# The low halves of a kernel's weights move from GpSimd to VectorE

## The chip, the cores and the metric

The kernel runs on one Trainium2 chip, on all 8 cores. Each core computes 4 of the 32 batches with all the weights; the cores don't talk to each other. The metric is the device time of the slowest core in microseconds. Engines are named as in the profile: PE (TensorE), DVE (VectorE), ACT (ScalarE), POOL (GpSimd), SP (the engine that only issues the transfers here).

## The reference

The input x has 32 batches of 64 tokens with 512 features, the context 32 batches of 512 tokens with 256 features. Three layers add to x one after the other, each on a layer-normalized x:

```python
x = x + xattn(layernorm(x), ctx, ctx)     # softmax((xn Wq + bq)(ctx Wk + bk)^T) (ctx Wv + bv)
x = x + attn(layernorm(x))                # q, k, v layer-normalized; phi = tanh(. Wf + bf) + 1;
                                          # keys weighted by a softmax of a mean query;
                                          # num / den, layernorm a, h = a + gelu(a W1 + b1) W2 + b2, plus its input
x = x + ffn(layernorm(x))                 # gate = 8 Sinkhorn rounds of x gate_w over 8 experts,
                                          # the best tokens of each expert times its 512x512 matrix
```

All is float32, with MLP width 2048, 16 heads of 32, and 8 experts.

## The kernel before

**Split float32.** PE multiplies in fp32r, a rounded form. To keep float32 accuracy each operand is held as a high half (the rounded value) and a low half (what the rounding lost), and three products are summed: high by high, weight high by data low, weight low by data high (`PARTS` = (0,0), (0,1), (1,0), first index the weight). The weights come as 38 units of 128 x 1024 that are treated so (numbers 0 to 37), and 8 more (the halves of the four gathered experts) are used whole, without a split. For each unit u: SP loads it into `stage[u % 6]`; ACT copies it, rounded, into `ring[u % 6]` (`highs`, L429, semaphore `hi_split`); then either POOL or DVE subtracts the high half from the staged value and writes the low half (`low`, L299, semaphores `lo_pool` and `lo_dve`); then PE uses both. SP may load unit u only when the low half of unit u - 6 is made, ACT may write its high half only when PE is done with unit u - 6.

**Units.** 0 to 3 are the cross attention's weights, 4 and 5 Wq, 6 and 7 Wk, 8 and 9 Wv, 10 and 11 the query feature map, 12 and 13 that of the keys, 14 to 29 the MLP in the order w1 0, w1 1, w1 2, w1 3, w2 0, w1 4, w2 1 and so on, 30 to 37 the four dense experts, two each.

**Who makes a low half.** `POOL_UNITS` (L71) holds the numbers that POOL makes; DVE makes the others: 1, 7, 12, 13, 18, 19, 21, 22, 24, 25, 27, 28, 31 and 35. Each engine runs its program in order. At chosen places stands `lows(n)`: make all low halves up to unit n that are this engine's and not yet made; each waits for its high half. PE waits for a low half by `wait_low(u)`, which counts how many units up to u belong to the same engine (L270).

**Order of the work.** The 256 tokens of a core are two tiles of 128. All engines' orders are written out by hand. In the attention stage PE forms q, k, v of tile 0 and 1 in turn (`projection`, each two units of six 512-column matmuls: four with the high weights, two with the low ones); DVE takes the statistics (`stats`), subtracts the mean and multiplies the gain (`centre`, L627), and then scales and shifts (`scale`, L633), for which POOL has computed the inverse deviation in two small operations (`rsqrt`, L363 and L365). PE transposes the result, ACT makes its high half (L442) and DVE its low half (`low_halves`, L640). Then follow query features (`stationary`, L995: 8 matmuls with the high weights first), the probe's scores (L762 to L775), the tanh features plus one (L787), values times scores (L800), keys by values (L1176), numerators by queries (L1187), the normalization of o (L627, L633), and `early_product` (L1221), two MLP units that tile 0 begins early. `keep_clock` puts ten idle matmuls in front of the transposes of o. In the MLP DVE makes, for each w1 unit, the two halves of the gelu output (L866, L867) and then `lows(U_W1[u] + 6)`. After it `x2(t)` adds the result, normalizes (L621) and PE transposes y; then `gate_logits(1)` (L1269) waits for y's low half, and the dense experts run with a Sinkhorn round between every few matmuls (L892 to L896, PE's part L1290).

POOL besides: all `rsqrt`, one residual addition (`add_norm`, L379), gain and shift of v (L405, L407: four operations of 128 x 512), and the residual addition of o (L416).

The functions that the change touches, with the lines of the profile:

Of the kernel before, what the change touches and what calls it, by code (L numbers as in the profile page):

```python
# [40 lines left out]
U_EXP = U_MLP + 2 * MLP_UNITS  # L41
# [4 lines left out]
U_GATHERED = U_EXP + 2 * DENSE  # L46
# [21 lines left out]
QUADS = 4  # L68

POOL_UNITS = {0, 2, 3, 4, 5, 6, 8, 9, 10, 11, 14, 15, 16, 17} | {u for u in range(20, U_EXP) if u % 3 == 2} | {30, 32, 33, 34, 36, 37}  # L71

def build(nc, d, out):
# [11 lines left out]
    with ctx:  # L86
# [123 lines left out]
        def bank(k):  # L210
            return banks[:, k, :]
# [58 lines left out]
        def wait_low(eng, u):  # L270

            on_pool = u in POOL_UNITS
            eng.wait_ge(lo_pool if on_pool else lo_dve, len([v for v in range(u + 1) if (v in POOL_UNITS) == on_pool]))

# [4 lines left out]
        def wait_tile(eng, n, t):  # L279

            if t == 0:
                eng.wait_ge(tile0_mm, NTH[n])
            else:
                eng.wait_ge(unit_mm, LAST_UNIT[n] + 1)
# [14 lines left out]
        def low(eng, u):  # L299

            eng.wait_ge(hi_split, u + 1)
            return eng.tensor_tensor(ring[:, u % RING, 1, :], stage[:, u % STAGES, :],  # L302
                                     ring[:, u % RING, 0, :].bitcast(fp32), ALU.subtract)
# [48 lines left out]
        def _(pool):  # L352
# [17 lines left out]
            def lows(upto):  # L370
                for u in range(done[0], upto + 1):
                    if u in POOL_UNITS:
                        low(pool, u).then_inc(lo_pool, 1)
# [221 lines left out]
        def _(dve):  # L595
# [13 lines left out]
            def lows(upto):  # L609
                for u in range(done[0], min(upto + 1, U_GATHERED)):  # L610
                    if u not in POOL_UNITS:
                        low(dve, u).then_inc(lo_dve, 1)
                done[0] = max(done[0], upto + 1)
# [30 lines left out]
            def norm_low(n, t):  # L644
                low_halves(xT, t, XT_BANKS[n][t], xT_hi, XT_NTH[n] * T + t, xT_lo)
# [19 lines left out]
            for t in range(T):  # L665
                dve.tensor_reduce(s0[:, t:t + 1], bank(S0_BANKS[t])[:, 0:2], AX, ALU.add).then_inc(s0_ready, 1)
            dve.wait_ge(s0_ready, T)
            for t in range(T):

                dve.wait_ge(sc_mm, t + 1)  # L670
                after(edge(dve.tensor_reduce(amax[:, t, 0:1], bank(6 + t), AX, ALU.max)))
                after(edge(dve.tensor_tensor(amax[:, t, 1:2], amax[:, t, 0:1], s0[:, t:t + 1], ALU.add)))
                dve.tensor_tensor(abias[:, t:t + 1], s0[:, t:t + 1], amax[:, t, 1:2], ALU.subtract)\
                    .then_inc(abias_ready, 1)
# [23 lines left out]
            dve.wait_ge(norm_ready["x1"], 1)  # L698
            dve.tensor_tensor(res[:, 0, :], bank(4), xn[:, 0, :], ALU.add).then_inc(xn_added[0], 1)
            norm_low("x1", 0)  # L700
            wait_tile(dve, "x_v", 1)
            dve.tensor_tensor(res[:, 1, :], bank(5), res[:, 1, :], ALU.add).then_inc(x1_ready, 1)
            dve.wait_ge(x1_ready, 1)
            stats("x1", 1, res[:, 1, :])
            norm("x1", 1, xn[:, 1, :], res[:, 1, :])
            lows(7)

            def project(n, t):

                wait_tile(dve, n, t)  # L710
                stats(n, t, bank(PROJ_BANK[n] + t))
# [3 lines left out]
            def queries(t):  # L715
                scale("q", t, qn[:, t, :], "betaq", centre("q", t, qn[:, t, :], bank(2 + t), "gq"))
# [13 lines left out]
            def keys_low(t):  # L730
                low_halves(kT, t, 2 + t, KT_hi, t, KT_lo)

            project("q", 0)
            dve.wait_ge(in_rows, 16)
            norm_low("x1", 1)
            queries(0)
            project("k", 0)
            keys(0)
            project("q", 1)
            queries_low(0)  # L740
            queries(1)
            project("k", 1)
            keys_low(0)
            keys(1)
            lows(12)
            queries_low(1)
            project("v", 0)
            values(0)
            keys_low(1)
            project("v", 1)  # L750

            dve.wait_ge(zeroed, 1)
# [50 lines left out]
            def blocks(t):  # L803

                for bt in range(BPT):
                    b = t * BPT + bt
                    if bt == 0:
                        dve.wait_ge(kv_mm, BPT * (t + 1))
                    else:
                        dve.wait_ge(kv_block, HC * (t + 1))  # L810
                    halves = banks[:, 2 * b:2 * b + 2, 0:2 * KVW].rearrange("p a (k w) -> p a k w", k=2)
                    first = 0 if bt == 0 else P
                    v = edge(dve.tensor_tensor(
                        kv[:, b, :, first:KVW].rearrange("p (a k) w -> p a k w", a=2), halves[:, :, :, first:KVW],
                        c["block_mask"][:, first:KVW].unsqueeze(1).unsqueeze(1).broadcast_to([P, 2, 2, KVW - first]), ALU.mult))
                    after(max(v, s0_done))
                    dve.tensor_tensor(kv[:, b, :, P:KVW], kv[:, b, :, P:KVW], s0kv[:, b], ALU.add).then_inc(kv_ready, 1)
# [23 lines left out]
            feature_map(1)  # L841
            blocks(0)
            blocks(1)

            ratios = attended(0, inverses(0, denominators(0)))
            after(ratios)
# [591 lines left out]
```

## Time and profile before

| what | value |
|---|---|
| median of 3 runs | 198.44 us (198.36 to 206.71) |
| profiled execution: span of the slowest core (core 4) | 197.2 us |
| spans of the eight cores | 193.6 to 197.2 us |
| busy PE / DVE / ACT / POOL on core 4 | 170.1 / 131.5 / 74.6 / 81.5 us |
| low halves on POOL | 24, 58.5 us |
| low halves on DVE | 14, 22.2 us |

### The profile page before, as it was taken

How to read it: one execution, taken by the hardware profiler on the slowest of the kernel's cores; microseconds unless marked ns; L12 is line 12 of the kernel's file. 1: busy time of each engine (PE TensorE's matmuls, PEld its weight loads, DVE VectorE, ACT ScalarE, POOL GpSimd, SP SyncE). 2: the span in 40 equal slices, each digit the busy share in tenths (PEclk: the TensorE clock that was granted, in tenths of full speed). 3: DMA queues.
4: the chain of work that ended last, by engine and by line, in shares of the span. 5: the costliest groups of instructions: out<-in, count | busy, mean ns of one | idle time of the engine just before them, and what ended most of it. 6: DMA issues, size and time to landing. Idle time of an engine off the chain costs nothing.

```text
span 197.2 us, 2581 instructions; the slowest of 8 cores (193.6 to 197.2 us)
## 1 busy us (share of the span) xinstructions
PE 170.1 (86%) x963; PEld 131.7 (67%) x964; DVE 131.5 (67%) x238; ACT 74.6 (38%) x132; POOL 81.5 (41%) x66
## 2 busy tenths in 40 slices
PE   7649999999987699639998999999996699399993
PEld 2249945468765586339657999999875488287742
DVE  2357133376999968994688489674475755846984
ACT  2081138744334434306113793445534134111210
POOL 1355040594666249990258045044537601700000
PEclk9856999999999999985589999999999999969998
DMA  6899999988532333063003533699985360000002
GB/s 124 264 330 337 330 322 343 321 293 257 188 110 106 114 102 106 0 195 124 3 2 106 213 99 117 232 283 325 324 268 171 103 209 7 0 0 0 0 0 106
DMA packets 8379, 32.22 MB, mean 163 GB/s; under 512 B 1064, under 2 KB 1448, under 8 KB 7856
## 3 DMA queue, kind: packets, MB, share of 16 engines
q1 hardware_dynamic: 8368, 32.07, 50.5%
q8 instruction: 7, 0.11, 0.2%
q14 instruction: 4, 0.03, 0.1%
HBM read 31.54 MB, written 0.52 MB: 163 GB/s over the span
## 4 chain that ended last, share of the span: by engine, by line
PE 45%; DVE 28%; DMA 15%; POOL 6%; issue 3%; ACT 1%; SPq 1%; DVEq 0%; POOLq 0%
PE banks L1016 23%; DMA stage<-in_weights 13%; PE banks L995 9%; DVE area L633 6%; DVE area L621 3%; PE banks L1176 3%; DVE area L787 3%; PE banks L970 2%; DMA res<-in_x 2%; PE banks L1221 2%; PE banks L1335 2%; DVE ring L302 1%; POOL ring L302 1%; DVE area L627 1%; DVE gates L893 1%
## 5 line engine op out<-in xcount | busy, mean ns | idle before, releaser
L302 POOL TENSOR_TENSOR ring<-stage,ring 128x1024 fp32r<-128x1024 f32 x24 | 58.5, 2448 | 54.5 <-ACT ring L435 54.5
L435 ACT CAST ring<-stage 128x1024 fp32r<-128x1024 f32 x38 | 39.1, 1055 | 17.0 <-DMA stage<-in_weights 12.5
L1016 PE MATMUL banks<-ring,xT 128*128 128x512 f32 x168 | 44.9, 413 | 0.0
L1016 PEld LDWEIGHTS banks<-ring,xT 128*128 128x128 f32 x168 | 31.0, 194 | 7.4 <-issue 1.4
L995 PE MATMUL banks<-xT,ring 128*128 128x256 f32 x192 | 26.8, 303 | 2.7 <-ACT xT L442 2.7
L995 PEld LDWEIGHTS banks<-xT,ring 128*128 128x128 f32 x192 | 26.4, 212 | 3.8 <-ACT ring L435 3.5
L302 DVE TENSOR_TENSOR ring<-stage,ring 128x1024 fp32r<-128x1024 f32 x14 | 22.2, 1594 | 2.0 <-ACT ring L435 1.9
L1016 PE MATMUL banks<-ring,gT 128*128 128x512 f32 x96 | 23.0, 392 | 0.0
L1016 PEld LDWEIGHTS banks<-ring,gT 128*128 128x128 f32 x96 | 17.6, 188 | 3.4
L442 ACT CAST xT<-banks 128x256 fp32r<-128x256 f32 x16 | 5.1, 377 | 19.9 <-PE banks L970 19.9
L970 PE MATMUL banks<-cst,area 128*128 128x128 f32 x32 | 5.2, 285 | 7.6 <-DVE area L633 4.0
L567 ACT ACTIVATE area<-banks,cols 128x256 f32<-128x256 f32 x16 | 6.7, 475 | 12.4 <-PE banks L995 12.1
L580 ACT COPY area<-banks 128x512 f32<-128x512 f32 x7 | 4.1, 589 | 19.3 <-PE banks L1016 19.3
L640 DVE TENSOR_TENSOR xT<-banks,xT 128x256 fp32r<-128x256 f32 x16 | 5.9, 417 | 8.1 <-ACT xT L442 8.1
L966 PE MATMUL banks<-idle 128*128 128x512 bf16 x25 | 10.0, 563 | 1.5 <-DVE idle L647 1.2
L866 DVE CAST gT<-area 128x512 fp32r<-128x512 f32 x8 | 5.0, 623 | 9.4 <-ACT area L567 9.4
L970 PEld LDWEIGHTS banks<-cst,area 128*128 128x128 f32 x32 | 3.4, 140 | 10.3 <-DVE area L633 5.8
L995 PE MATMUL banks<-qT,ring 128*128 128x256 f32 x72 | 9.5, 287 | 0.3 <-DVE qT L640 0.3
L995 PEld LDWEIGHTS banks<-qT,ring 128*128 128x128 f32 x72 | 8.9, 191 | 0.6 <-DVE qT L640 0.5
L1176 PE MATMUL banks<-area 64*128 64x132 f32 x32 | 5.2, 443 | 3.9 <-DVE area L801 3.9
L1176 PEld LDWEIGHTS banks<-area 64*128 64x128 f32 x32 | 5.0, 327 | 4.3 <-issue 4.3
L966 PEld LDWEIGHTS banks<-idle 128*128 128x128 bf16 x26 | 3.3, 132 | 6.6 <-issue 5.3
(186 smaller groups left out, 245.5 us busy)
## 6 DMA issues: line engine op xcount, KB each, us to landing
stage<-in_weights SPq DMA_DIRECT2D x42, 512.0 KB, 5.5
area<-in_ctxT SPq DMA_DIRECT2D x1, 2048.0 KB, 15.4
area<-in_ctx SPq DMA_DIRECT2D x2, 1024.0 KB, 19.4
rows<-in_rows SPq DMA_DIRECT2D x1, 2048.0 KB, 28.2
rows<-in_weights SPq DMA_DIRECT2D x4, 512.0 KB, 8.8
res<-in_x SPq DMA_DIRECT2D x2, 256.0 KB, 3.4
cst<-in_consts SPq DMA_DIRECT2D x1, 469.5 KB, 19.1
out<-res SPq DMA_DIRECT2D x1, 256.0 KB, 2.2
```

Source lines behind the costliest of these rows:

```text
L302: return eng.tensor_tensor(ring[:, u % RING, 1, :], stage[:, u % STAGES, :], ring[:, u % RING, 0, :].bitcast(fp32), ALU.subtract)
L435: act.copy(ring[:, u % RING, 0, :], stage[:, u % STAGES, :]).then_inc(hi_split, 1)
L567: ins = act.activation(g32[:, u % 2, o, :], bank(H1_BANKS[u % 4])[:, o * TOK:(o + 1) * TOK], ACT.Gelu, bias=b1c[:, f:f + 1])
L621: dve.tensor_scalar(out_, in_, mv[n][:, t, 0:1], rstd[n][:, t:t + 1], ALU.subtract, ALU.mult)\
L633: dve.scalar_tensor_tensor(out_, out_, rstd[n][:, t:t + 1], row[shift], ALU.mult, ALU.add)\
L640: dve.tensor_tensor(dst[:, 1, 2 * i:2 * i + 2, tile_cols(t)], split(bank(bk), DC)[:, 2 * i:2 * i + 2, :], dst[:, 0, 2 * i:2 * i + 2, tile_ ...
L787: dve.tensor_scalar(pqT[:, 2 * u:2 * u + 2, :], pqT[:, 2 * u:2 * u + 2, :], 1.0, None, ALU.add)\
L966: pe.matmul(bank(bk), idle[:, 0:P], idle[:, :], start=True, stop=True)
L970: ins = pe.transpose(bank(bk)[:, k * P:(k + 1) * P], in_(k), ident)
L995: ins = pe.matmul(outs[o], ring[:, u % RING, w, at:at + P], x[:, l, k, :], start=(done[o] == 0), stop=(done[o] == len(PARTS) * DC - 1))
L1016: ins = pe.matmul(out_, x(l, k), ring[:, u % RING, w, k * D:(k + 1) * D], start=(first and k == 0 and n == 0), stop=(last and k == 1 and n ...
L1176: ins = pe.matmul(bank(2 * b + k // 2)[:, (k % 2) * KVW:(k % 2 + 1) * KVW], pk[bt * NQ:(bt + 1) * NQ, t, k * P:(k + 1) * P], sv[bt * NQ:(b ...
```

## The change

POOL keeps two units, 36 and 37 (`U_GATHERED` is 38). DVE makes the other 36, at new places in its order.

```diff
-POOL_UNITS = {0, 2, 3, 4, 5, 6, 8, 9, 10, 11, 14, 15, 16, 17} | {u for u in range(20, U_EXP) if u % 3 == 2} | {30, 32, 33, 34, 36, 37}
+POOL_UNITS = frozenset({U_GATHERED - 2, U_GATHERED - 1})
...
             dve.wait_ge(s0_ready, T)
+            lows(3)
             for t in range(T):
...
             norm_low("x1", 0)
+            lows(4)
             wait_tile(dve, "x_v", 1)
...
             norm("x1", 1, xn[:, 1, :], res[:, 1, :])
-            lows(7)
+            lows(5)
...
             project("q", 0)
+            lows(6)
             dve.wait_ge(in_rows, 16)
             norm_low("x1", 1)
             queries(0)
+            lows(7)
             project("k", 0)
             keys(0)
             project("q", 1)
             queries_low(0)
             queries(1)
+            lows(8)
             project("k", 1)
             keys_low(0)
             keys(1)
-            lows(12)
+            lows(9)
             queries_low(1)
             project("v", 0)
             values(0)
             keys_low(1)
+            lows(11)
             project("v", 1)
...
             blocks(1)
+            lows(15)
 
             ratios = attended(0, inverses(0, denominators(0)))
```

`lows(2)`, `lows(13)`, `lows(19)`, the ones in the MLP and `lows(U_EXP + 5)` stay where they are in DVE's order, but now make every unit up to their number: `lows(13)` units 12 and 13, `lows(19)` units 16 to 19, `lows(U_EXP + 5)` units 32 to 35. POOL's own `lows` calls stay and find nothing to do but units 36 and 37.

## Rows read from the trace of the kernel before

**Rows 1.** The page: span, busy time of each engine, and the chain that ended last.
```profile
span 197.2 us, 2581 instructions; the slowest of 8 cores (193.6 to 197.2 us)
...
PE 170.1 (86%) x963; PEld 131.7 (67%) x964; DVE 131.5 (67%) x238; ACT 74.6 (38%) x132; POOL 81.5 (41%) x66
...
PE 45%; DVE 28%; DMA 15%; POOL 6%; issue 3%; ACT 1%; SPq 1%; DVEq 0%; POOLq 0%
```

**Rows 2.** Windows, core 4: window, length, busy PE, PEld, DVE, ACT, POOL, clock, DMA, GB/s.
```profile
47.50:62.00 14.50, 12.58 (x61) 9.54 (x60) 13.20 (x19) 5.74 (x10) 9.47 (x9) 1.00 0.42 135
62.00:74.00 12.00, 10.37 (x81) 8.68 (x79) 10.03 (x18) 5.78 (x11) 5.23 (x8) 1.00 0.39 126
...
110.60:144.30 33.70, 33.70 (x217) 30.78 (x217) 22.92 (x23) 18.71 (x29) 12.44 (x5) 1.00 0.73 243
...
87.26:100.30 13.04, 12.71 (x73) 9.88 (x75) 8.65 (x24) 4.16 (x10) 2.60 (x3) 0.50 0.25 79
...
171.60:175.60 4.00, 4.00 (x13) 3.29 (x14) 1.71 (x9) 0.00 (x0) 0.00 (x0) 0.58 0.00 0
```

**Rows 3.** The ring tile's low halves by engine: ns minimum, median, maximum; first and last start.
```profile
L302 POOL TENSOR_TENSOR ring<-stage,ring x24: 2337/2404/2712, 11.6 to 169.2; 128x1024 fp32r<-128x1024 f32 x24
...
L302 DVE TENSOR_TENSOR ring<-stage,ring x14: 1210/1220/3430, 13.6 to 157.5; 128x1024 fp32r<-128x1024 f32 x14
```

**Rows 4.** Timeline, 43 to 56 us: start, duration, instruction, idle before and its releaser.
```profile
43.23 4.39 PE L1016 MATMUL banks<-ring,xT 128*128 128x512 f32 x18
...
45.55 0.55 DVE L621 TENSOR_SCALAR xn<-res,mv_x,rstd_x 128x512 f32<-128x512 f32 x1 [1.00 <-POOL rstd_x L365]
...
46.02 1.22 DVE L302 TENSOR_TENSOR ring<-stage,ring 128x1024 fp32r<-128x1024 f32 x1
47.15 0.69 DVE L616 BATCH_NORM_STATS2 bn_q<-banks 128x6 f32<-128x512 f32 x1
...
48.09 0.65 ACT L442 CAST xT<-banks 128x256 fp32r<-128x256 f32 x2 [1.07 <-PE banks L970]
...
53.70 2.40 POOL L302 TENSOR_TENSOR ring<-stage,ring 128x1024 fp32r<-128x1024 f32 x1
53.83 2.81 DVE L633 SCALAR_TENSOR_TENSOR area<-area,rstd_k,rows 128x512 f32<-128x512 f32 x1 [0.28 <-POOL rstd_k L365]
```

**Rows 5.** Timeline, 67 to 106 us.
```profile
67.54 5.62 PE L995 MATMUL banks<-qT,ring 128*128 128x256 f32 x44 [0.34 <-DVE qT L640]
...
73.45 1.27 POOL L379 TENSOR_TENSOR res<-res,xn 128x512 f32<-128x512 f32 x1
...
81.22 5.08 DVE L787 TENSOR_SCALAR area<-area 128x512 f32<-128x512 f32 x2
...
87.26 5.24 PE L1176 MATMUL banks<-area 64*128 64x132 f32 x32 [3.90 <-DVE area L801]
...
94.50 0.17 DVE L824 TENSOR_SCALAR den<-banks 128x16 f32<-128x16 f32 x1 [0.76 <-PE banks L1187]
...
98.32 0.75 DVE L633 SCALAR_TENSOR_TENSOR area<-area,rstd_o,rows 128x512 f32<-128x512 f32 x1 [0.83 <-POOL rstd_o L365]
...
105.17 0.66 PE L970 MATMUL banks<-cst,area 128*128 128x128 f32 x4 [0.82 <-DVE area L633]
```

**Rows 6.** Timeline, PE, 149 to 172 us.
```profile
149.60 0.66 PE L970 MATMUL banks<-cst,area 128*128 128x128 f32 x4 [1.91 <-DVE area L621]
...
160.20 0.95 PE L1269 MATMUL banks<-gw_pair,xT 128*128 128x16 f32 x8
...
171.60 0.40 PE L1290 MATMUL banks<-gates,cst 128*128 128x16 f32 x2 [3.19 <-DVE gates L896]
```

**Rows 7.** Cores: span and mean granted clock of core 2.
```profile
core 2: 194.8 us, clock 0.956
```

**Rows 8.** Timeline of core 2, PE, at 101 us.
```profile
101.36 5.60 PE L1221 MATMUL banks<-ring,xT 128*128 128x256 f32 x32
```

**Rows 9.** Waits of SP's queue: total us, times, longest.
```profile
SPq L312 <- POOL ring L302: 83.9, 18, 15.7
```

## The prediction

> **What bounds the kernel now.** I read the head of the page, the group lines and the cores first, then walked the timeline of the slowest core. The span is 197.2 us and the chain that ended last is 45% PE, 28% DVE, 15% DMA, 6% POOL [rows 1]. The median of the runs shown is 198.44 us, so 1.24 us lie around the profiled span; I make the sum on the span and carry it to the median as a difference. No engine bounds the whole. Up to about 43 us the stages also wait for arriving weights (the chain's DMA share), from 110 to 144 us PE is never idle [rows 2], and between them lies the attention stage, where DVE is busy 13.2 of 14.5 us and 10.0 of 12.0 us while the PE clock stays at its upper level, 2.4 GHz (1.00) [rows 2]. That is where the change puts most of its work, so that stretch decides.
>
> The prices: a low half costs POOL 2.40 us and DVE 1.22 us (medians; DVE's maximum is 3.43) [rows 3]. DVE's next instruction starts 1.13 us after such a one [rows 4]; I use 1.13 for spacing and 1.22 where somebody waits for the result. The 24 POOL ones fill 58.5 of its 81.5 busy us [rows 1, 3]. After the change 22 of them move, 22 x 1.13 = 24.9 us for DVE, whose busy time is 131.5 us.
>
> **What DVE gets back.** Where a POOL operation on SBUF runs beside them, some DVE instructions stretch. The scale of a normalized tile (L633) takes 0.75 us alone [rows 5] and 2.81 us when a POOL low half started 0.13 us before it; DVE is released only when POOL is done [rows 4]. The two additions of L787 take 5.08 us beside two POOL low halves, where L621, the same engine operation at the same size, takes 0.55 us [rows 4, 5]. Over 48 to 106 us I count, by the same comparison, 0.9 + 2.1 + 1.2 + 1.8 us on the scales of q and k, 2.1 on that of o, 4.0 on L787: 12 us, of which the chain sees only a part. The page "SBUF — State Buffer" of the Trainium skill (Who interferes with whom) calls the port pair of the two engines an exclusive lock that the first to start holds for its whole instruction; by that, too, these stalls vanish when POOL is quiet, but POOL's own four multiplications and additions (L405, L407) stay and still block. The 2.81 us agree with it.
>
> **Front, 0 to 43 us: nothing.** Low halves 0 to 3 on DVE end within 1 us of when they ended on POOL, in slack: PE needs the first only after 16 matmuls. They cost nothing; without the cover it would be at most 1 us. The DMAs of units 6 and 7 are issued up to 1 us later into a queue that is full until 45 us. I bound this stretch at -0.3 to +1.0.
>
> **Projections, 43 to 73 us.** Here a low half is no longer made as soon as its high half is there, but at its place in DVE's order, and PE, which reads four high-half matmuls (0.244 us each, 4.39/18 [rows 4]) of a unit before the low ones, must wait.
> Low 4 comes at 43.95, in time. It pushes the second tile's statistics by 1.13, less 0.3 that POOL now answers sooner, so its norm, now at 45.55 [rows 4], ends 47.0. Low 5 stands behind that norm: 48.15, wanted by PE at 45.5. Stall 2.65.
> Low 6 stands behind the statistics of q, which wait for PE's product at 48.8: ready 50.85, wanted at 49.65. Stall 1.2.
> Low 7 stands behind norm_low of the second tile and both halves of queries(0). PE transposes at 51.4, ScalarE needs until 52.75 (0.65 us for its pair of copies, [rows 4]), DVE 0.65 + 1.45, low 7: 56.1, wanted at 52.85. Stall 3.3.
> Low 8 (64.9) is met. Low 9 stands behind statistics, keys_low and keys(1): 69.05, wanted at 66.4. Stall 2.65. Low 10, behind queries_low(1), values(0) and keys_low(1): 76.65, wanted at 74.3 after 8 high matmuls. Stall 2.35. With 16 + 24 matmuls of some 0.12 us more (5.62 us for 44 [rows 5]) the query features end at 81.4. They end at 73.16 now [rows 5]. So PE is 8.2 us later: 12.15 us of new stalls, less the waits of 0.6 to 1.3 us that PE had for scales and earlier starts of DVE.
>
> **Scores, 73 to 87 us: most of it comes back.** DVE's low 12 and 13 follow values(1) at 80.3 and alternate with POOL's add_norm (1.27 us [rows 5]) and its four L405/L407 operations of 1.3 us. The last of these ends at 88.0 to 88.5, and the small score operations (L772 to L775) are held between them as now; the scores are ready at 88.5, 0.5 us before the L787 that starts behind them, and L787 starts at 81.22 now [rows 5]: 7.5 later. But then L787 costs 1.1 us instead of 5.08. The first weighted values are ready and PE starts L1176 at 90.9 instead of 87.26 [rows 5]: 3.6 later.
> Here the clock enters. Now PE is idle 3.9 us before L1176 and its clock is at 0.50, the lower level of 1.2 GHz, from 87.26 to 100.3 [rows 2]; L1176 takes 5.24 us for 32 matmuls. After the change PE works almost without a pause from 76.7 to 90.9, so I take the upper level there, and 2.6 us for L1176.
>
> **To the second transposes of o.** The last blocks end at 94.85, and lows(15), 14 and 15 on DVE, stands in front of the denominators: they start at 97.1 against 94.50 [rows 5], 2.6 later. The scale of o, tile 1, loses its POOL neighbour, low 17: 2.81, the pattern of [rows 4], becomes 0.75 [rows 5]. So the transposes that start at 105.17 [rows 5] start at 105.7. Sum up to here: +0.55. If the clock is low in L1176 all the same, 2.5 more.
>
> **The MLP, 110 to 144 us: nothing.** DVE has per pair of units 1.1 us of g and two low halves, 3.4 us, in 5.6 us of PE. Each is wanted five units after it can be made, some 14 us. The DMA of a unit now waits for DVE's low half of the unit six before it, instead of POOL's; the same cover hides that. Without it, each late low half would cost up to 1.2 us.
>
> **The last normalization, 144 to 160 us.** POOL's low 32 and 33 stretch the norm of tile 0 by 2.0 us beyond its 0.55 [rows 4], as they do to each L787, and PE, which waits 1.91 us before the transposes at 149.60 [rows 6], waits for nothing: -1.95. Tile 1 likewise gets its norm at 153.6, before PE is there (154.1). But DVE then makes low 32 to 35 in front of norm_low, four by 1.13, and the gate logits wait: 153.65 + 4.5 + 0.5 = 158.7, against 160.20 [rows 6]. What is late next is thus DVE. Together -1.5, not -3.6.
>
> **Sinkhorn and the rest: nothing.** Low 36 and 37 stay on POOL, follow the same high halves, and hold DVE as now: PE waits 3.19 [rows 6], then the lower clock (0.58 [rows 2]).
>
> **The sum without new clock losses:** 0.0 + 0.55 + 0.0 - 1.5 + 0.0 = -0.95, or 197.5 us against 198.44.
>
> **The clock in the new stalls.** Between 45.5 and 56.1 us PE stands 7.15 us and works 3.5. In the trace a wait of 3.19 us [rows 6] was followed by a clock of 0.58 for 4 us, and the one of 3.9 us by 0.50 [rows 2]. No row shows this pattern before a 512-column product; from the nearest I expect the lower level from about 56 us. Then the 12 matmuls of the second q tile take 5.9 us instead of 2.95, the transposes and copies behind them a little longer: +3.6, and DVE is on that path. Bounds: 0 (the clock stays) and 6 (the next projection at the lower level too, less 1.4 us of slack there). I take 3.6, nearest to the row with 3.19 us. A second place is the wait for o, 98.2 to 101.6, after which 32 matmuls of L1221 can take 1.5 us more (5.60 on core 2, whose clock is down there [rows 8], against 32 x 0.128 = 4.1 [rows 5]), up to 3 with the transposes.
> The page "TensorE: Matmul & The Clock Gate" of the Trainium skill (Part 1) calls 1.2 GHz the default, which activity lifts; by it the new stalls lead to the forecast below, and the trace agrees where its longest waits stand.
>
> **Forecast:** 198.44 - 0.95 + 3.6 = 201.1 us; I say 201.0. Own range 199 to 203.
>
> **Rivals.**
> (a) The clock holds in the new stalls: 197.5 us. For it: between 62 and 74 us the clock holds at 1.00 on this core with waits of 1.3 us [rows 2]. Against it: the waits are now two and a half times that. Chance 0.22.
> (b) DVE becomes the bound of the attention stage more than I count, ending slower. The mechanism: the clock is low in the projections and again at L1176 or o, so neither the 2.5 us of the score stage nor the upper level of the early products comes: 201.0 + 2.5 + 1.5 = 205. It decides from the point where PE's idle share before 60 us pulls the clock down and V's and FQ's products do not restore it before 87. For it: eight cores draw, and the slowest counts (core 2 has 194.8 [rows 7], core 4 197.2 [rows 1]). Chance 0.28.
> (c) Contention is the real bound: freed of POOL, DVE also hands its tiles earlier than my row-by-row walk says, PE's stalls are half as long (-4), and the clock stays: 193.5. For it: the 12 us counted above, and 83.9 us of waits of the DMA queue for POOL's low halves [rows 9]. Against: those waits end at loads nobody needs yet, and the order of DVE is fixed. Chance 0.08. The page "GPSIMD Engine Reference" of the Trainium skill (4.1 Engine selection) would have it so: elementwise work belongs on VectorE, GpSimd being about half as fast at two inputs; the trace agrees on that ratio, 2.40 to 1.22 us.
> (d) The lows stay late but POOL hardly fills the gap, i.e. the change moves nothing: excluded, since 22 of 24 units leave its set.
> The forecast keeps 0.42. Of these, faster by over 2% (under 194.5; 2% is about what a measurement of this kernel can tell from no change) comes from (c): 0.08; slower (over 202.4) from (b) and the upper edge of the forecast: 0.28 + 0.05; the rest 0.59. Range: from 196 to 206, which leaves out (c) and the tail of (b).
>
> **What the changed kernel's profile would show.** DVE's low halves at 1.21 to 1.22 us each, 36 of them, POOL's busy time near 27 us. PE waiting on DVE ring L302 five times between 45 and 77 us, 2 to 3 us each. L787 at about 1.1 us for two, the scale of o at 0.75. FQ ending near 81 us, L1176 starting near 91 (94 with the clock loss). A granted clock under 1 between 55 and 65 us: this step is the least sure. Gate logits waiting for norm_low of y behind low 35. I am wrong if PE takes its low halves without waiting, or if the stretch from 110 to 144 us is no longer free of waits.

## The result, and the profile of the changed kernel

The changed kernel took 202.81, 204.31, 205.78 and 213.79 us (median 205.05), the kernel before 198.36, 198.44, 203.92 and 206.71 us (median 201.18). In some executions the cores of half the chip run for long stretches at a granted clock near 0.81, which makes them longer whatever the kernel; the ratio and every comparison below leave such executions and cores out, and of the kernel before 198.36, 198.44, 199.20 and 199.34 us remain. So it is 204.31 against 198.40 us, a ratio of 1.030, 95% interval 1.020 to 1.040. The changed kernel is slower. The forecast was 201.0 us against 198.44, a ratio of 1.013, below that interval.

The profiled execution took 202.81 us, with a span of 199.9 us on core 7. Three differences of the kernels must be kept apart: +5.9 us between the medians of whole runs, +2.7 us between the slowest cores of the two profiled executions (199.9 against 197.2), and +4.0 us between the means of their eight cores. The account below explains the last, which repeats: the mean of the eight spans is 198.6, 198.8 and 199.4 us in the three runs of the changed kernel, 194.6, 194.4 and 194.5 in three of the kernel before. Around the slowest core's span lay 1.24 us in the profiled run before and lie 2.1 to 2.9 us in the three runs of the changed kernel; but two further runs of the kernel before have 1.8 and 2.7 us there too, so this part varies from run to run and cannot be put down to the change.

The head of the page, the busy times and the chain, against [rows 1]:

```profile
span 199.8 us, 2582 instructions; the slowest of 8 cores (196.8 to 199.9 us)
...
PE 172.8 (86%) x964; PEld 133.0 (67%) x964; DVE 132.1 (66%) x260; ACT 74.2 (37%) x132; POOL 29.2 (15%) x44
...
PE 57%; DVE 27%; issue 4%; DMA 3%; POOL 3%; ACT 3%; SPq 1%; DVEq 0%; ACTq 0%; POOLq 0%
```

The low halves by engine, against [rows 3]:

```profile
L302 POOL TENSOR_TENSOR ring<-stage,ring x2: 2344/2365/2386, 168.3 to 170.6; 128x1024 fp32r<-128x1024 f32 x2
...
L302 DVE TENSOR_TENSOR ring<-stage,ring x36: 1192/1219/2296, 11.4 to 156.4; 128x1024 fp32r<-128x1024 f32 x36
```

DVE makes 22 more low halves and its busy time is 0.6 us longer (131.5 to 132.1): nearly all that it took on, 22 at 1.22, it got back from instructions that no longer stretch beside POOL. A larger load of DVE is thus not what makes the kernel slower; early_lows below tests it. The chain has gone from DMA (15% to 3%) to PE (45% to 57%). What PE waits for (releaser: total us, times, longest):

```profile
PE banks L1023 <- DVE ring L302: 8.2, 4, 2.8
PE banks L1297 <- DVE gates L903: 3.2, 1, 3.2
PE banks L977 <- DVE area L633: 2.9, 2, 2.7
PE banks L1002 <- DVE ring L302: 2.4, 1, 2.4
PE banks L1276 <- DVE xT L640: 2.3, 1, 2.3
```

(Behind the edits the lines are 7 higher: L1016 is L1023, L1290 is L1297; L787 is L793.) The 10.6 us in which PE waits for a low half are new: the kernel before has no such wait among those of 0.3 us and more. The timeline of core 7 where they begin, against [rows 4]:

```profile
43.42 2.93 PE L1023 MATMUL banks<-ring,xT 128*128 128x512 f32 x6 [2.55 <-DVE ring L302]
...
46.76 1.22 PE L1023 MATMUL banks<-ring,xT 128*128 128x512 f32 x2 [0.41 <-DVE ring L302]
...
51.07 0.75 DVE L633 SCALAR_TENSOR_TENSOR area<-area,rstd_q,rows 128x512 f32<-128x512 f32 x1
...
51.74 1.22 DVE L302 TENSOR_TENSOR ring<-stage,ring 128x1024 fp32r<-128x1024 f32 x1
...
53.01 5.07 PE L1023 MATMUL banks<-ring,xT 128*128 128x512 f32 x14 [2.84 <-DVE ring L302]
```

The third wait ends 0.05 us after the low half at 51.74 does, which stood behind statistics, scale and transposed halves in DVE's order. The scale itself took 0.75 us, not 2.81 [rows 4]. Then the feature maps, scores and o, against [rows 5]:

```profile
67.26 0.73 PE L1023 MATMUL banks<-ring,xT 128*128 128x512 f32 x2 [2.37 <-DVE ring L302]
...
74.98 5.04 PE L1002 MATMUL banks<-qT,ring 128*128 128x256 f32 x40 [2.39 <-DVE ring L302]
...
86.78 0.75 DVE L793 TENSOR_SCALAR area<-area 128x512 f32<-128x512 f32 x2
...
88.85 2.94 PE L1183 MATMUL banks<-area 64*128 64x132 f32 x32
...
95.23 0.17 DVE L830 TENSOR_SCALAR den<-banks 128x16 f32<-128x16 f32 x1
...
102.89 1.27 POOL L416 TENSOR_TENSOR res<-res,area 128x512 f32<-128x512 f32 x1
...
103.03 1.68 DVE L633 SCALAR_TENSOR_TENSOR area<-area,rstd_o,rows 128x512 f32<-128x512 f32 x1 [0.83 <-POOL rstd_o L365]
...
104.77 0.65 PE L977 MATMUL banks<-cst,area 128*128 128x128 f32 x4 [0.15 <-DVE area L633]
```

L793 takes 0.75 us for both instead of 5.08, and the keys-by-values product 2.94 us without a wait, instead of 3.90 us of waiting and 5.24 of work. And the end, against [rows 6]:

```profile
147.17 0.65 PE L977 MATMUL banks<-cst,area 128*128 128x128 f32 x4
...
153.04 4.62 DVE L302 TENSOR_TENSOR ring<-stage,ring 128x1024 fp32r<-128x1024 f32 x4
...
157.58 0.75 DVE L640 TENSOR_TENSOR xT<-banks,xT 128x256 fp32r<-128x256 f32 x2
...
158.39 1.48 PE L1276 MATMUL banks<-gw_pair,xT 128*128 128x16 f32 x8 [2.31 <-DVE xT L640]
...
161.43 2.91 PE L1023 MATMUL banks<-ring,xT 128*128 128x512 f32 x6
...
168.28 4.68 POOL L302 TENSOR_TENSOR ring<-stage,ring 128x1024 fp32r<-128x1024 f32 x2 [15.74 <-ACT ring L435]
...
168.70 2.00 DVE L900 TENSOR_TENSOR gates<-gates,col_inv 128x16 f32<-128x16 f32 x1
...
173.05 0.61 PE L1297 MATMUL banks<-gates,cst 128*128 128x16 f32 x2 [3.19 <-DVE gates L903]
...
176.48 2.91 PE L1023 MATMUL banks<-ring,xT 128*128 128x512 f32 x6
```

The wait of 1.91 us before y's transposes is gone; a new one of 2.31 us, behind four low halves in a row, stands before the second gate logits. The windows of core 7 (columns as in [rows 2]):

```profile
44.00:52.00 8.00, 5.76 (x16) 3.83 (x14) 4.34 (x8) 1.66 (x4) 1.67 (x2) 0.65 0.44 141
...
58.00:99.00 41.00, 34.00 (x226) 25.51 (x224) 34.33 (x68) 17.89 (x35) 12.67 (x15) 1.00 0.32 99
...
104.00:158.00 54.00, 51.92 (x325) 46.26 (x324) 38.84 (x53) 27.08 (x44) 3.28 (x7) 1.00 0.66 209
158.00:164.00 6.00, 5.61 (x19) 4.84 (x20) 1.64 (x9) 0.59 (x1) 0.00 (x0) 0.57 0.66 229
172.00:179.00 7.00, 5.95 (x16) 4.89 (x17) 2.88 (x11) 0.00 (x0) 0.96 (x1) 0.54 0.00 0
```

In three of these windows PE's clock is low: in the early stalls (0.65), behind the gate logits (0.57: six matmuls take 2.91 us instead of 1.64), and behind the 3.19 us wait (0.54). It is low again from 53.0 to 56.4 us, also in the early stalls, and from 100.8 to 104.2 us, outside these windows. The kernel before has only the fall behind the 3.19 us wait at this end of the program (0.58, [rows 6] and [rows 2]), and there it ends at 175.6 us after 3.4 us, where core 7 now stays low from 172.5 to 179.3 us. A low clock does not show as a wait; that is why the table of waits above explains less than the whole.

### The profile page after: what moved, and what is told of

It is laid out like the page before. It is cut to its first block, busy times and chain, and to the rows that moved or that the text cites. A ratio compares the mean times of both kernels' runs of the same rounds, so it can differ in the third digit from the quotient of the medians.

```text
span 199.8 us, 2582 instructions; the slowest of 8 cores (196.8 to 199.9 us)
## 1 busy us (share of the span) xinstructions
PE 172.8 (86%) x964; PEld 133.0 (67%) x964; DVE 132.1 (66%) x260; ACT 74.2 (37%) x132; POOL 29.2 (15%) x44
## 4 chain that ended last, share of the span: by engine, by line
PE 57%; DVE 27%; issue 4%; DMA 3%; POOL 3%; ACT 3%; SPq 1%; DVEq 0%; ACTq 0%; POOLq 0%
PE banks L1023 29%; PE banks L1002 14%; DVE ring L302 10%; DMA stage<-in_weights 3%; PE banks L977 3%; DVE area L633 2%; PE banks L1228 2%; PE banks L1342 2%; PE banks L1105 1%; DVE area L627 1%; DVE gates L900 1%; ACT ring L435 1%; DVE xT L640 1%; DVE gates L903 1%; PE banks L1331 1%
## 5 line engine op out<-in xcount | busy, mean ns | idle before, releaser
L1023 PE MATMUL banks<-ring,xT 128*128 128x512 f32 x168 | 53.3, 465 | 8.2 <-DVE ring L302 8.2
L1023 PEld LDWEIGHTS banks<-ring,xT 128*128 128x128 f32 x168 | 35.1, 223 | 19.3 <-DVE ring L302 10.9
L302 DVE TENSOR_TENSOR ring<-stage,ring 128x1024 fp32r<-128x1024 f32 x36 | 44.0, 1258 | 0.6 <-ACT ring L435 0.6
L1002 PE MATMUL banks<-xT,ring 128*128 128x256 f32 x192 | 25.6, 295 | 2.3 <-ACT xT L442 2.3
L1002 PEld LDWEIGHTS banks<-xT,ring 128*128 128x128 f32 x192 | 25.2, 203 | 3.0 <-ACT ring L435 2.7
L1023 PE MATMUL banks<-ring,gT 128*128 128x512 f32 x96 | 23.0, 391 | 0.0
L1023 PEld LDWEIGHTS banks<-ring,gT 128*128 128x128 f32 x96 | 17.6, 188 | 3.4
L873 DVE CAST gT<-area 128x512 fp32r<-128x512 f32 x8 | 3.4, 426 | 8.7 <-ACT area L567 8.7
L973 PE MATMUL banks<-idle 128*128 128x512 bf16 x26 | 8.1, 464 | 1.2 <-DVE idle L647 1.2
L1228 PE MATMUL banks<-ring,xT 128*128 128x256 f32 x48 | 7.8, 330 | 0.0
L1228 PEld LDWEIGHTS banks<-ring,xT 128*128 128x128 f32 x48 | 7.4, 236 | 0.4 <-issue 0.4
L977 PEld LDWEIGHTS banks<-cst,area 128*128 128x128 f32 x32 | 4.0, 147 | 4.5 <-DVE area L633 3.5
L899 DVE RECIPROCAL col_inv<-banks 128x16 f32<-128x16 f32 x8 | 2.1, 258 | 7.2 <-PE banks L1297 7.2
```

What stands on the lines that cost most here:

```text
L973: pe.matmul(bank(bk), idle[:, 0:P], idle[:, :], start=True, stop=True)
L977: ins = pe.transpose(bank(bk)[:, k * P:(k + 1) * P], in_(k), ident)
L1002: ins = pe.matmul(outs[o], ring[:, u % RING, w, at:at + P], x[:, l, k, :], start=(done[o] == 0), stop=(done[o] == len(PARTS) * DC - 1))
L1023: ins = pe.matmul(out_, x(l, k), ring[:, u % RING, w, k * D:(k + 1) * D], start=(first and k == 0 and n == 0), stop=(last and k == 1 and n ...
L1228: ins = pe.matmul(bank(EARLY_BANK[u, t])[:, 0:256], xT[:, l, k, tile_cols(t)], ring[:, U_W1[u] % RING, w, k * 256:(k + 1) * 256], start=(( ...
```

## The experiments

To compare whole programs I cut each core's PE timeline at the same instructions: start = first q product; A to the probe's product (L1151 before: projections and feature maps); B to keys by values; C to the transposes of early h1; D to the first gate logits; E to the second gate logits; F to the transposed gates (the dense experts with the Sinkhorn rounds); G to the end. Means over the cores of one profiled execution each, in us; "cores" says how many count:

```
kernel           cores  start   A      B      C      D      E     F      G     span
before             8    40.27  30.06  13.98  22.77  42.63  8.03  19.12  17.71  194.56
after              8    39.28  40.56   8.82  20.29  40.60  8.64  22.93  17.43  198.56
y_first            8    38.82  40.84   8.82  20.28  40.60  6.37  23.11  17.67  196.53
only_proj          8    40.06  41.79  14.74  22.08  42.63  8.05  19.52  17.50  206.36
only_experts       8    39.90  31.33  16.88  22.64  40.61  8.64  21.82  17.43  199.24
only_14_17         6    40.82  31.07  11.05  20.95  43.03  8.04  19.00  17.48  191.43
experts_on_pool    4    38.58  42.15   8.75  20.27  42.94  8.04  19.12  17.90  197.75
early_lows         8    39.60  29.76  11.86  20.80  40.60  8.64  22.04  17.65  190.94
sink_dve           8    38.99  41.80   8.76  20.27  40.59  8.64  17.08  17.45  193.60
mix                6    39.68  30.26  10.19  21.14  43.33  8.21  15.42  17.46  185.68
pool_32_33         8    39.60  41.83   8.87  20.28  42.64  6.37  20.46  17.43  197.47
pool_34            8    38.62  42.62   8.64  20.28  40.60  9.53  19.48  17.44  197.22
all_dve_best       8    39.35  29.80  11.91  20.63  40.60  6.37  16.91  17.46  183.04
mix_best           8    39.37  30.05  10.43  21.20  40.60  6.37  16.72  17.41  182.15
```

B to E repeat within 0.1 us from core to core where the clock does; A and F scatter with it. After less before: start -1.0, A +10.5, B -5.2, C -2.5, D -2.0, E +0.6, F +3.8, G -0.3, in all +4.0. Two pieces need a cause: A, and F, where the change leaves the low halves of the stage alone.

F can be taken apart by what the clock does in it. On cores where it does not fall F is 17.9 to 18.1 us (cores 2 and 5 before, 0 and 3 of pool_34). A short fall behind the 3.19 us wait makes it 19.5, a long one, as on core 7 above, 20.7 to 21.0, and a fall behind the second gate logits adds 1.6 if short and 3.1 if long. Added up over the cores, an estimate: of the +3.8 us of F, 2.5 are the new fall behind the gate logits (8 of 8 cores, none before), and 1.3 are the old fall, which is long on 6 cores and short on one where it was short on 6.

**y_first.** The wait before the second gate logits is taken away by order alone.

```diff
 x2(1)
-lows(U_EXP + 5)
+lows(U_EXP + 3)
 norm_low("y", 1)
+lows(U_EXP + 5)
```

> The changed kernel, with DVE making the low halves of y's second tile after low 33 and before low 34 and 35, instead of behind all of low 32 to 35. Theory A (the loss that was not forecast: PE waits 2.3 us for y's low half before the second gate logits, and this wait brings the clock down in the expert stage): that wait falls from 2.31 us to under 0.4, the stretch from the second gate logits to the transposed gates goes from about 24 us back to about 19.6 us on most cores, and the time is within 1% of the kernel before (ratio 0.99 to 1.01). Theory B (the clock falls in the expert stage for a reason that lies further ahead, or by chance): the wait is gone, but the stretch stays at 22 to 24 us and the ratio stays at 1.015 to 1.03.

Measured: 203.62 and 203.84 us, against 199.20 and 199.34 for before beside it; the 95% interval of the ratio, 1.000 to 1.032, settles nothing, but the stages do. E falls from 8.64 to 6.37, by the wait. F stays at 23.1, and the clock still falls behind the gate logits, on 7 of 8 cores, though shorter than in the changed kernel. Core 2:

```profile
156.30 0.48 PE L1298 MATMUL banks<-gates,cst 128*128 128x16 f32 x2 [0.72 <-DVE gates L896]
156.63 2.91 PE L1024 MATMUL banks<-ring,xT 128*128 128x512 f32 x6
...
104.00:153.00 49.00, 49.00 (x308) 44.03 (x307) 34.63 (x47) 26.16 (x42) 1.58 (x4) 1.00 0.67 216
156.60:159.50 2.90, 2.90 (x9) 2.33 (x9) 0.94 (x5) 0.00 (x0) 0.00 (x0) 0.50 0.89 319
```

For 49 us PE does not pause once; 3 us later comes one wait of 0.72 us, and then a clock of 0.50. So the 2.3 us wait is not needed for the fall, and the theory that it brings the clock down does not hold.

**only_proj, only_experts, only_14_17.** Each gives one group of units to DVE and leaves the others on POOL, with the changed places of `lows`. `BEFORE` is short for the set of the kernel before.

```diff
-POOL_UNITS = frozenset({U_GATHERED - 2, U_GATHERED - 1})
+POOL_UNITS = BEFORE - {4, 5, 6, 8, 9, 10, 11}     # only_proj
+POOL_UNITS = BEFORE - {30, 32, 33, 34}            # only_experts
+POOL_UNITS = BEFORE - {14, 15, 16, 17}            # only_14_17
```

> The kernel before with only low 4, 5, 6, 8, 9, 10 and 11 moved to DVE, at the changed kernel's places. The prediction's walk: PE waits for low halves four or five times between 40 and 77 us, the query features end 8 to 12 us later, and since low 14 to 16 stay on POOL and hold L793 (5.1 us for its two) and the scale of o (2.8 us), nearly nothing of it comes back: 7 to 9 us slower (ratio 1.035 to 1.045). Rival (the later stages have slack that takes up the delay): 2 to 3 us slower (ratio 1.01 to 1.015).

> The kernel before with only low 30, 32, 33 and 34 moved to DVE, at the changed kernel's places. Theory A: the second gate logits come 1.4 us earlier after the first x2 than before, PE waits 2.3 us there, and the stretch from there to the transposed gates grows from 19.5 to 22 to 24 us; in sum 1 to 3 us slower (ratio 1.005 to 1.015). Theory B (the loss comes from further ahead): the same wait, but a stretch of 19.5 us, and 1.5 us faster (ratio 0.99).

> The kernel before with only low 14, 15, 16 and 17 moved to DVE, at the changed kernel's places. The prediction's walk: the two of L793 take 1.1 us instead of 5.1, PE starts L1183 about 4 us earlier, its wait ahead of it nearly vanishes and the clock stays up there, lows(15) costs about 1.5 us ahead of the denominators, the scale of o gives 1 to 2 us: 4 us faster (ratio 0.975 to 0.985). Rival (the four on DVE cost what POOL's quiet gives): no difference (ratio 0.995 to 1.005).

Measured, only_proj: 210.24 and 211.13 us against 199.20 and 199.34, 11 us more, where 7 to 9 were expected and the whole change costs 5.9. A is +11.7 and nothing comes back in B (+0.8), since POOL still works beside the score stage (core 4):

```profile
88.05 7.49 POOL L302 TENSOR_TENSOR ring<-stage,ring 128x1024 fp32r<-128x1024 f32 x3
90.74 5.08 DVE L793 TENSOR_SCALAR area<-area 128x512 f32<-128x512 f32 x2
...
96.78 5.24 PE L1183 MATMUL banks<-area 64*128 64x132 f32 x32 [3.73 <-DVE area L807]
```

only_14_17: 193.38 us, where before took 199.20 and 199.34 beside it. B is -2.9 and C -1.8, the larger part of what the change gains there (-5.2 and -2.5); these four units are wanted late, so nothing waits for them. Around the keys-by-values product the clock stays up on cores 0, 1 and 7 and is low for 3.4 to 6.8 us on 4, 5 and 6, where it was low for 6.8 to 13.7 us on all eight before. Core 0 of it:

```profile
80.98 0.75 DVE L793 TENSOR_SCALAR area<-area 128x512 f32<-128x512 f32 x2
83.02 2.94 PE L1183 MATMUL banks<-area 64*128 64x132 f32 x32
```

only_experts: 204.05 us, against 199.20 and 199.34, more than either theory had; the mean span is +4.7. D -2.0 and F +2.7: the four units of the experts bring both the gain before y and, on 5 of the 8 cores, the lower clock behind the gate logits (F 21.2 to 24.2 there, 18.0 to 19.6 on the other three). It also shows what the moved places cost by themselves, with low 7 and 12 made later: A +1.3, B +2.9, which neither theory had counted.

**experts_on_pool, pool_32_33, pool_34.** The reverse: the changed kernel, with some of the last units given back to POOL.

```diff
-POOL_UNITS = frozenset({U_GATHERED - 2, U_GATHERED - 1})
+POOL_UNITS = frozenset({30, 32, 33, 34, 36, 37})  # experts_on_pool
+POOL_UNITS = frozenset({32, 33, 36, 37})          # pool_32_33
+POOL_UNITS = frozenset({34, 36, 37})              # pool_34
```

> The changed kernel with low 30, 32, 33 and 34 given back to POOL. Theory B1 (what brings the clock down in the expert stage is that PE no longer has the two waits of 1.9 and 1.6 us for y that POOL's low halves cause): the stretch from the second gate logits to the transposed gates is 18.0 to 19.6 us on all cores against 24 in the changed kernel, the two waits are back, and the kernel is 2 to 3 us faster than the changed one (ratio to before 1.01 to 1.02). Theory B2 (the clock falls there because of the attention stage or by the later arrival): the stretch stays at 22 to 24 us, ratio 1.03 to 1.04.

> The changed kernel with low 32 and 33 given back to POOL: they stretch the norm of y's first tile again. What is looked at is the clock of the eight cores behind the second gate logits, not the time. Theory Y0 (the fall there depends on PE having lost its wait for y's first tile): PE waits 1.9 us before the first transposes of y again and the first fall is gone on at least 6 cores, so the stretch from the second gate logits to the transposed gates is 18.0 to 19.6 us. Theory Y1 (it depends on the wait for y's second tile alone): the first fall stays on at least 5 cores, stretch 22 to 24 us.

> The changed kernel with low 34 given back to POOL: it stretches the norm of y's second tile, where PE then waits 1.5 us, and not that of the first. Theory Y0: the first fall of the clock stays on at least 5 cores, stretch 21 to 24 us. Theory Y1: it is gone on at least 6 cores, stretch 18.0 to 19.6 us. If it is gone in both kernels, any wait of 1.5 to 2 us ahead does it; if it stays in both, something else does.

Measured: experts_on_pool took 201.23 us. With all four back it has F at 19.12, as before, and D at 42.94: gain and loss both gone. With 32 and 33 alone on POOL the clock behind the gate logits stays at 1.00 on 8 of 8 cores, and PE's wait before y's transposes is back. Core 2:

```profile
PE banks L977 <- DVE area L621: 1.9, 1, 1.9
...
147.00:172.00 25.00, 20.76 (x105) 16.50 (x103) 16.73 (x36) 9.63 (x14) 10.30 (x8) 1.00 0.40 141
```

Its F is 20.5 and not 19.1, for the old fall is long on 5 of its 8 cores; the wait ahead of it is 3.2 us as before. pool_34 has the fall behind the gate logits on 4 of 8 cores and none on the others, which neither expectation had. The first six expert matmuls behind the second gate logits on its cores 0 and 2, after the same wait of 1.3 us:

```profile
163.75 1.64 PE L1023 MATMUL banks<-ring,xT 128*128 128x512 f32 x6
```

```profile
161.79 2.91 PE L1023 MATMUL banks<-ring,xT 128*128 128x512 f32 x6
```

The whole times hardly differ: 202.32 and 202.38 us for pool_32_33, 203.80 and 201.21 for pool_34; and the sum of D, E and F is 69.5 with the 1.9 us wait (pool_32_33), 69.6 without it (pool_34), 69.8 before and 72.2 after.

Over all kernels here the fall behind the second gate logits comes on none of 40 cores where POOL makes low 32 and 33, and on 40 of 64 where DVE makes them: 8 of 8 in the changed kernel and sink_dve, 7 in y_first, 5 in only_experts and early_lows, 4 in pool_34, 2 in all_dve_best, 1 in mix_best. So taking 32 and 33 from POOL makes this fall possible, and does not make it sure. Nor does the 1.9 us wait protect the clock by itself: in mix, which has it, the clock falls right behind it on 4 of 6 cores (142.9 to 149.7 us on core 2) and D is 0.9 to 1.2 us longer there; so it does on 2 of 6 in only_14_17 and 1 of 4 in experts_on_pool.

**early_lows.** The same work on DVE, 22 more low halves, but low 5 to 11 placed one step or more earlier.

```diff
 norm_low("x1", 0)
-lows(4)
+lows(6)
 ...
 norm("x1", 1, xn[:, 1, :], res[:, 1, :])
-lows(5)
+lows(7)
 ...                       # lows(6), lows(7), lows(8) go
 keys(0)
+lows(9)
 project("q", 1)
 ...
 keys(1)
-lows(9)
+lows(11)
 ...                       # the lows(11) behind keys_low(1) goes
```

> The changed kernel with low 5 to 11 made earlier in DVE's order, where DVE stood idle; DVE has the same work. Theory P (the places in DVE's order make PE wait): the waits for low 5, 6, 7, 9 and 10, 9.9 us in sum in the changed kernel, fall to 2 to 4 us, the clock holds between 40 and 60 us on most cores, and the stretch from the first q product to the probe's product shrinks from 39 to 43 us to 33 to 36 us; the kernel is 3 to 6 us faster than the changed one. Rival L (DVE's load there is the cost, wherever a low half stands): the stretch stays above 38 us.

Measured: 194.32, 196.60, 196.87 and 197.86 us, against 202.81 to 205.78 for the changed kernel and 198.36 to 199.34 for before. A is 29.76, 0.3 under before and 10.8 under the changed kernel, more than the 33 to 36 us that theory P had. The waits for a low half on core 6, and the one wait that its earlier place makes, 1.89 us before the second tile's transposes (core 4):

```profile
PE banks L1020 <- DVE ring L302: 0.6, 1, 0.6
```

```profile
46.35 0.66 PE L974 MATMUL banks<-cst,xn 128*128 128x128 f32 x4 [1.89 <-DVE xn L621]
```

The place in DVE's order, not the work, costs the 10.5 us, with the lower clock that the stalls bring. B is 3.0 longer than in the changed kernel: part of what A gains, DVE wants later.

**sink_dve.** Low 36 and 37 go to DVE as well, behind Sinkhorn rounds whose result PE does not want at once.

```diff
+POOL_UNITS = frozenset()
 ...
+if r in (3, 5): lows(U_GATHERED - 2 + (r == 5))
```

> The changed kernel with low 36 and 37 made by DVE too, behind Sinkhorn rounds 4 and 6; POOL makes none. Expected from the rows: the wait of 3.2 us and the two instructions of 2.0 and 1.9 us vanish, two waits of about 1 us take their place, and the second fall of the clock does not come; the stretch from the second gate logits to the transposed gates shrinks from 24 to 19 to 20.5 us. Rival: the clock falls again behind the two waits of 1 us, and the stretch stays above 22 us.

Measured: 197.94 and 200.65 us, against 202.81 to 205.78 for the changed kernel. F is 17.05 to 17.11 on all cores, less than the 19 to 20.5 expected. Core 0, the low half and the two waits that were one of 3.19 us:

```profile
170.14 1.22 DVE L302 TENSOR_TENSOR ring<-stage,ring 128x1024 fp32r<-128x1024 f32 x1
...
172.41 0.39 PE L1299 MATMUL banks<-gates,cst 128*128 128x16 f32 x2 [0.24 <-DVE gates L903]
...
176.10 0.39 PE L1299 MATMUL banks<-gates,cst 128*128 128x16 f32 x2 [0.18 <-DVE gates L903]
```

With the wait the second fall is gone on all cores; the first is there on all 8, but short on each. F drops by 5.9 us (22.93 to 17.08). By the prices above, an estimate: 2.5 of them are the wait with the held instructions behind it (17.9 us without a fall, against 15.4 in mix, which has neither), 2.4 the old fall, 0.9 the shorter new one. The wait and the held instructions were there before the change too.

**mix, all_dve_best, mix_best.** The versions that the runs point to. mix is the kernel before with units 14 to 17, 36 and 37 on DVE (`lows(15)` behind `blocks(1)`, the two of sink_dve in the rounds). all_dve_best joins early_lows, y_first and sink_dve: no low half is left on POOL. mix_best is mix with 30 and 32 to 34 on DVE too, and y_first's order.

```diff
+POOL_UNITS = BEFORE - {14, 15, 16, 17, 36, 37}    # mix
+POOL_UNITS = frozenset()                          # all_dve_best
+POOL_UNITS = BEFORE - {14, 15, 16, 17, 30, 32, 33, 34, 36, 37}    # mix_best
```

> The kernel before with low 14 to 17 (14 and 15 behind the last blocks) and low 36 and 37 (behind Sinkhorn rounds 4 and 6) on DVE, all the rest as before. Expected: 4 us from L787 and the scale of o, 1 to 3 us from the Sinkhorn rounds, together 4 to 7 us faster than before (ratio 0.965 to 0.98). Rival: the clock takes the second part back: ratio 0.98 to 0.99.

> The three edits of the order put together, all 38 low halves on DVE: low 5 to 11 early, y's second low half ahead of low 34 and 35, low 36 and 37 behind Sinkhorn rounds 4 and 6. If the gains of the single kernels add up, the stages sum to 183 us of span on an undisturbed core, 10 to 12 us less than before (ratio 0.93 to 0.955). Rival (the clock takes a part back, once in the attention and once in the expert stage): 186 to 189 us, ratio 0.955 to 0.975.

> POOL keeps low 0 and 2 to 11 (without 7) and 20, 23, 26, 29; DVE makes the others, with y's second low half ahead of low 34 and 35 and low 36 and 37 behind Sinkhorn rounds 4 and 6. If the stages add up: 181 to 184 us of span on an undisturbed core, ratio 0.925 to 0.95, that is the same as or 1 to 2 us better than the kernel with all low halves on DVE. Rival: the clock falls behind the gate logits as wherever low 32 to 34 left POOL, 1.7 us more, and the two kernels are the same within 1%.

Measured, against 198.36 to 199.34 us for before: mix 189.33 us; all_dve_best 185.75, 186.02 and 186.51; mix_best 186.79 and 186.04. So with the low halves in other places, and 36 and 37 on DVE too, the idea of the change makes the kernel about 6% faster than before, and it makes hardly a difference then whether the projections' are on POOL or DVE.

all_dve_best also shows what stays open. From early h1 to the second gate logits it has the order and the times of y_first (D 40.60, E 6.37), yet 6 of 8 cores keep the clock. The same instructions on its cores 0 and 4:

```profile
150.50 0.40 PE L1297 MATMUL banks<-gates,cst 128*128 128x16 f32 x2 [0.72 <-DVE gates L893]
150.74 1.64 PE L1023 MATMUL banks<-ring,xT 128*128 128x512 f32 x6
```

```profile
150.98 0.57 PE L1297 MATMUL banks<-gates,cst 128*128 128x16 f32 x2 [0.71 <-DVE gates L893]
151.39 2.91 PE L1023 MATMUL banks<-ring,xT 128*128 128x512 f32 x6
```

The waits are 0.72 and 0.71 us; six matmuls then take 1.64 us on one core and 2.91 on the other.

## Why the prediction was wrong: its steps, one by one

Core 7 of the changed kernel starts the first q product at 38.28 us, core 4 of [rows 4] at 43.23. To compare its times with the prediction's, 4.95 us are added to them here.

- *Prices.* Right: 1.22 us on DVE, POOL busy 29.2 (forecast near 27). The 12 us that DVE gets back are there: from the first q product to early h1 its instructions other than low halves sum to 52.6 us before and 40.8 after. Another 9 us come back ahead of this stretch and behind it, which the prediction did not count.
- *Front.* Start 1.0 us earlier in the mean, outside the bounds of -0.3 to +1.0. Single executions of before start 38.5 to 43.2 us from core to core, so this is not resolved.
- *Projections, +8.2 and clock +3.6.* In size right: A +10.5 against 11.8. Five waits on core 7, all at the places named: 2.55, 0.41, 2.84, 2.37 and 2.39 us against 2.65, 1.2, 3.3, 2.65 and 2.35. The second is small, for the lower clock came from 47.8 to 54.6 us, ahead of the 56 us of the forecast, and again from 58.0 to 61.4: the six matmuls before it took 2.93 us, so PE wanted the low half later. On core 0, whose low clock lay mostly ahead of the stalls (37.7 to 44.5 us of its own time), A is 37.64, +7.8, near the walk without a clock loss; the others have 39.2 to 43.1, so the clock cost 1.6 to 5.5 us there, an estimate.
- *Scores.* B -5.2 against -4.6. L793 takes 0.75 us for both (forecast 1.1), the product starts at 93.8 (forecast 94 with the clock loss ahead of it), and takes 2.94 (2.6). It is at the upper clock, as assumed.
- *To the transposes of o.* C -2.5 against -3.1. The scale of o took 1.68 us, not 0.75: POOL's residual addition L416 (1.27 us, started 0.14 before) stands beside it, an operation that I had listed among POOL's own and then left out of the walk.
- *The second place of the clock.* The clock did fall between 97.6 and 107.3 us on 7 of 8 cores. Forecast up to +3; it cost nothing: C is 20.27 to 20.30 on all eight, with and without it.
- *MLP: nothing.* Right: 54 us with 51.92 of PE's, the rest around the second gate logits.
- *The last normalization, -1.5.* Right: D -2.0 and E +0.6, together -1.4, and the wait behind low 32 to 35 at its place: the second gate logits start at 163.3, against 158.7 and the 0.55 and 3.6 us that the forecast has ahead of them, 162.9.
- *Sinkhorn and the rest: nothing.* This is the step that failed: F is +3.8 in the mean, +4.5 in the median. I saw that the order of the stage and low 36 and 37 are unchanged, and took the clock from [rows 2] as given. In its place the runs show two things. A new fall of the clock behind the gate logits, 0 of 8 cores before, 8 of 8 after, worth about 2.5 us: it goes when POOL gets low 32 and 33 back (pool_32_33: 0 of 8), so the edit of the y section opened the way to it. And the old fall behind the 3.19 us wait stays, on 7 of 8 cores (6 before), and is mostly twice as long, worth about 1.3 us; why it is longer no run isolates. The gain of 2.0 us in D was real and was paid back twice behind it.

With F at +3.8 in place of 0, the sum of -0.95 + 3.6 would have been +6.5; the errors of the other terms take 2.5 off (A -1.3, start -1.0, B -0.6, G -0.3, C +0.6, D with E +0.1), and the spans show +4.0.

Rival (b), DVE the bound and 205 us, came to the right time by luck: its clock losses at L1176 and o did not occur or cost nothing. Rivals (a) and (c) both had the clock hold in the new stalls, which it did not. The falls behind waits of 2.5 to 3.2 us agree with what the Trainium skill's "TensorE: Matmul & The Clock Gate" (Part 1) has of the gate, activity lifting the clock and idleness lowering it. The same part states that where the switch falls varies from run to run, as the monitor does not start with the kernel; the two cores of all_dve_best would fit that, though no run here proves it. Shown is that giving 32 and 33 back takes the fall behind the second gate logits away on 8 of 8 cores, and that removing the 2.3 us wait does not. What decides between two cores with the same order, and between kernels where 8 cores fall and kernels where 1 does, stays open.

## What to carry to other kernels

Before moving producer work to an in-order engine, write down for each piece when it is wanted and what it stands behind: here 22 pieces cost 0.6 us of the engine's busy time, the places of low 5 to 11 cost 10.5 us, and the same pieces one step earlier cost nothing in their stage and 3.0 us in the next. Then ask of each removed wait which clock PE will have behind it: a stage whose instructions are untouched lost 3.8 us here, and no table of waits shows it. The parts of a change that pay (here the four units that nobody wants soon) are found by making each part alone.

## What the runs showed of the hardware

- A short DVE instruction can be held for nearly the whole of POOL's: the 16-column L900 took 2.00 us beside POOL's low half, 0.17 to 0.18 us in sink_dve without it. It ended at 170.70 us, when POOL's second low half had begun at 170.6. "SBUF — State Buffer" of the Trainium skill (Who interferes with whom) states that a DVE instruction with two inputs in SBUF contends with a POOL instruction that reads SBUF; the trace agrees. The dearest place for it was thus among the smallest instructions of a latency chain, before the change as after (1.99 us for the same instruction, L893, before).
- The lower clock can follow a single wait of 0.72 us, 3 us behind 49 us of unbroken matmuls, and on equal cores with waits of 0.72 and 0.71 us it falls on one and not on the other.
- The lower clock at 99 to 104 us (16 matmuls in 3.55 us on core 7, 2.14 on core 6, which has no fall there) cost the stage nothing, since PE had a DVE wait behind it, 0.15 us on core 7 and 1.56 on core 6; the early fall, on the path, cost 1.6 to 5.5 us.
